# Attention: cosine tiles as two 64-row products in two row groups, and the next stage's weights loaded in the last pair

## What was changed

A cosine tile's two products each take 64 rows: the product of keys 0 to 511 reads partitions 0 to 63, that of keys 512 to 1023 partitions 64 to 127. Eight of the nine plane pairs fit in 64 rows; the ninth, the lowest plane of the queries with the lowest of the keys, is dropped. The query rows are laid in both halves, and the key rows of each half are 512 wide. The clearing by GpSimd and SyncE's wait for it go. A head's cosine rows are loaded by 12 DMAs in place of 6. The loads of the next stage's weights move from ahead of the first pair to ahead of the last.

```diff
-        fk = [take(S // 2).bitcast(BF16) for _ in range(2)]
+        fk = [take(S // 4).bitcast(BF16) for _ in range(2)]
...
         share = take(S)
+        o += S // 2
         prefetched = o
...
         def load_f(sp, g, hh):
             gh = 2 * g + hh
-            for rep in range(3):
-                sp.dma_start(fq[hh][rep * 24:rep * 24 + 24, :],
-                             fq_planes[:, bass.ds(gh, 1), :, :].rearrange("l o d n -> l (o d) n")).then_inc(f_in[hh], 16)
-                sp.dma_start(fk[hh][rep * 24:rep * 24 + 24, :],
-                             fk_planes[rep, bass.ds(gh, 1), :, :].rearrange("o d n -> (o d) n").partition_broadcast(3)).then_inc(f_in[hh], 16)
+            for c in range(2):
+                for rep, n in enumerate((3, 3, 2)):
+                    at = 64 * c + rep * 24
+                    sp.dma_start(fq[hh][at:at + n * NQ, :],
+                                 fq_planes[0:n, bass.ds(gh, 1), :, :].rearrange("l o d n -> l (o d) n")).then_inc(f_in[hh], 16)
+                    sp.dma_start(fk[hh][at:at + n * NQ, :],
+                                 fk_planes[rep, bass.ds(gh, 1), :, c * 512:(c + 1) * 512].rearrange("o d n -> (o d) n").partition_broadcast(n)).then_inc(f_in[hh], 16)
...
-        F_IN, C_IN = 6 * 16, 8 * 16
+        F_IN, C_IN = 12 * 16, 8 * 16
...
-            sp.wait_ge(rows_cleared, 4)
             for hh in range(2):
                 load_f(sp, 0, hh)
             for hh in range(2):
                 load_c(sp, 0, hh)
             load_v(0)
-
+            pair_sp(0, first=True)
+            with sp.Fori(1, PAIRS - 1) as g:
+                pair_sp(g)
             for dst, src in ((w1, rows(t["L0_attn_W1"])), (w2, rows(t["L0_attn_W2"])), (wm, rows(t["L0_attn_Wm"])),
...
-            pair_sp(0, first=True)
-            with sp.Fori(1, PAIRS - 1) as g:
-                pair_sp(g)
             pair_sp(PAIRS - 1, last=True)
...
-            for a in fq + fk:
-                pool.memset(a, 0.0).then_inc(rows_cleared, 1)
...
-                            last = pe.matmul(bank(2 * (u % 2) + c), fq[hh][:, st * P:(st + 1) * P],
-                                             fk[hh][:, c * 512:(c + 1) * 512], start=True, stop=True)
+                            last = pe.matmul(bank(2 * (u % 2) + c), fq[hh][64 * c:64 * c + 64, st * P:(st + 1) * P],
+                                             fk[hh][64 * c:64 * c + 64, :], start=True, stop=True)
```

More of the change, by code:

```diff
@@ L380, in build_program @@
         stage = sem("stage")
-        rows_cleared = sem("rows_cleared")
         score_made = sem("score_made")
```

## What the kernel has to compute

```python
qq = einsum('bnsd,ndq->bnsq', Q, Wc2q) + bc2q     # 8 features per head and row
kq = einsum('bnsd,ndq->bnsq', K, Wc2q) + bc2q
dots = einsum('bnsq,bntq->bnst', qq, kq)
fid = dots / maximum(|qq| * |kq|, 1e-8)           # the cosine
qw = fid * (1.0 + 0.1 * sin(fid * pi))
cw = einsum('bnsd,bntd->bnst', Q, K) / sqrt(32)
aw = 0.5 * qw + 0.5 * cw
heads = einsum('bnst,bntd->bnsd', softmax(aw), V)
```

## The kernel as it stood

| what | value |
|---|---|
| time, median of 3 | 2274.33 us (2274.32 to 2274.57) |
| the profiled execution | 2271.98 us, its span 2270.2 us |
| TensorE matmul busy | 1847.6 us, 81% |
| VectorE / ScalarE busy | 1447.1 us, 64% / 1112.5 us, 49% |
| mean DMA rate | 66 GB/s over the span |
| chain that ended last | TensorE 40%, issue 22%, VectorE 18%, ScalarE 9% |

### Profiler output for the unedited kernel

How to read it: one execution, slowest core, us unless ns; L and a number is a source line. 1 busy time by engine, 2 the same in 40 slices (tenths; PEclk the granted TensorE clock), 3 DMA queues, 4 the chain that set the end, 5 groups by cost and what they waited for, 6 DMA issues and landing times.

```text
span 2270.2 us, 29653 instructions
## 1 busy us (share of the span) xinstructions
PE 1847.6 (81%) x8758; PEld 1084.0 (48%) x8851; DVE 1447.1 (64%) x2605; ACT 1112.5 (49%) x1612; POOL 314.3 (14%) x225
## 2 busy tenths in 40 slices
PE   7965799999999999996699999773988785639883
PEld 5641355555555555554456555532464544425552
DVE  4876688888888888881567776437575646211113
ACT  3545799999999999993111111131414140101113
POOL 0000000000000000000111211023132534322222
PEclk9986899999999999997799999986989797859997
DMA  4643212111121111114401010000010101023445
GB/s 128 174 141 93 95 61 64 63 61 63 64 65 60 63 62 58 59 48 122 125 10 47 9 55 28 18 20 0 19 56 10 66 17 54 25 93 86 101 97 163
DMA packets 183408, 150.00 MB, mean 66 GB/s; under 512 B 88186, under 2 KB 155122, under 8 KB 183351
## 3 DMA queue, kind: packets, MB, share of 16 engines
q1 hardware_dynamic: 174998, 140.67, 20.2%
q0 software_dynamic: 7680, 8.56, 2.0%
q10 hardware_dynamic: 672, 0.07, 0.0%
HBM read 94.95 MB, written 54.44 MB: 66 GB/s over the span
## 4 chain that ended last, share of the span: by engine, by line
PE 40%; issue 22%; DVE 18%; ACT 9%; POOL 5%; SPq 3%; DMA 1%; DVEq 1%; POOLq 0%; ACTq 0%
PE banks L1879 8%; PE banks L2195 5%; PE banks L1824 5%; PE banks L2054 4%; DVE arena L1339 4%; PE banks L1837 4%; ACT arena L955 3%; PE banks L1859 3%; DVE arena L1355 3%; PE banks L2201 2%; DVE arena L1404 2%; POOL x_by_expert L759 2%; ACT arena L934 1%; PE banks L1848 1%; PE banks L2130 1%
## 5 line engine op out<-in xcount | busy, mean ns | idle before, releaser
L1339 DVE SCALAR_TENSOR_TENSOR arena<-arena,banks 128x1024 f32<-128x1024 f32 x256 | 310.1, 1219 | 70.0 <-ACT arena L955 59.3
L1355 DVE CUSTOM_DVE_ANT_0 arena<-arena,banks 128x1024 f32<-128x1024 f32 x256 | 306.9, 1219 | 24.2 <-PE banks L1879 8.6
L969 ACT ACTIVATE arena<-arena 128x1024 f32<-128x1024 f32 x256 | 291.9, 1144 | 21.5 <-DVE arena L1355 19.7
L955 ACT ACTIVATE arena<-banks 128x1024 f32<-128x1024 f32 x256 | 261.5, 1027 | 50.8 <-PE banks L1859 37.4
L1824 PEld LDWEIGHTS banks<-arena 128*128 128x128 f32 x2048 | 231.9, 141 | 91.1 <-issue 64.3
L1824 PE MATMUL banks<-arena 128*128 128x128 f32 x2048 | 270.8, 275 | 3.5 <-ACT arena L934 1.3
L1879 PE MATMUL banks<-arena 128*128 128x512 bf16 x977 | 249.2, 384 | 27.4 <-DVE arena L1355 12.4
L2054 PE MATMUL banks<-arena 128*128 128x512 f32 x448 | 207.3, 624 | 28.4 <-DVE arena L1628 10.1
L934 ACT ACTIVATE arena<-banks 128x512 f32<-128x512 f32 x336 | 191.6, 600 | 12.5 <-PE banks L1824 12.5
L1859 PE MATMUL banks<-arena 128*128 128x512 bf16 x466 | 150.8, 399 | 49.3 <-DVE arena L1339 23.6
L1987 PE MATMUL banks<-arena 128*128 128x512 f32 x384 | 172.6, 600 | 3.4 <-ACT arena L1027 3.4
(11 more groups left out here) (227 smaller groups left out, 2684.1 us busy)
## 6 DMA issues: line engine op xcount, KB each, us to landing
arena<-in_L_attn_x SPq DMA_DIRECT2D x16, 512.0 KB, 5.0
arena<-q_planes SPq DMA_DIRECT2D x64, 128.0 KB
arena<-k_planes SPq DMA_DIRECT2D x64, 128.0 KB
q_planes<-arena SPq DMA_DIRECT2D x16, 384.0 KB, 2.9
k_planes<-arena SPq DMA_DIRECT2D x16, 384.0 KB, 4.3
arena<-q_planes SPq DMA_DIRECT2D x32, 192.0 KB
arena<-k_planes SPq DMA_DIRECT2D x32, 192.0 KB
arena<-fq_planes SPq DMA_DIRECT2D x96, 48.0 KB
```

Of the source, the lines that this page charges most:

```text
L955: act.activation(sn[u % 2], bank(2 * (u % 2), 2), ACT.Sin, scale=SIN_SCALE).then_inc(sin_made, 1)
L969: act.activation(logits[:, u, :], logits[:, u, :], ACT.Exp, scale=-1.0, bias=nmax[:, u:u + 1], accum_out=rsum[:, u:u + 1]).then_inc(exp_ma ...
L1339: dve.scalar_tensor_tensor(out=logits[:, u, :], in0=sn[u % 2], scalar=10.0, in1=bank(2 * (u % 2), 2), op0=ALU.add, op1=ALU.mult).then_inc( ...
L1355: dve.tensor_tensor_reduce(out=logits[:, u, :], in0=logits[:, u, :], in1=bank(2 * (u % 2), 2), scale=1.0, scalar=3.0e38, op0=ALU.add, op1= ...
```

## Measured

Change in run time: +0.74%.

| what | before | after |
|---|---|---|
| time, median of 4 | 2274.45 us | 2292.38 us (2288.78 to 2294.99) |
| ratio of the two | | 1.0074, 95% interval 1.0057 to 1.0091 |
| the profiled execution, its span | 2271.98 us, 2270.2 us | 2293.33 us, 2291.6 us |
| TensorE matmul busy | 1847.6 us | 1829.0 us |

The kernel became slower by 17.9 us. TensorE does less and the time grows, so the question is what took over. The page's chain that ended last, in the kernel after, names it: SyncE's queue (SPq), 3% before, now leads.

What follows compares the result with a forecast made beforehand. It took TensorE as nearly full in steady sine phases, with ScalarE nearly as full. Products -10, start of pair 1 -10.5, added issues +3.5, first sine phase -2: -19, so 2255 us, range 2240 to 2267.

Steps and rivals of the forecast that it cites:

- The two products run side by side, 0.2 us less per tile, 0.7 us per pair: Steady pairs' sine phases: a cosine tile's two products overlap in two row groups; 0.7 us for each of 15 pairs, -10 us.
- The weight loads gone from the start, -10.5 us: Start of pair 1: cosine rows no longer issued behind weight loads; 8.5 us back plus 2 for slow first products.
- the slow start: Start of pair 1: after the pause the clock is granted at 0.50, first products take about twice as long; 2 us.
- The added issues cost +3.5 us, at the start: Stage start: 12 issues per head delay the first tile by 4.5 us, issuing starts about 1 us sooner; +3.5.
- 2 us gained in the first sine phase, at a granted 0.50: First sine phase, granted clock 0.50: ScalarE's and VectorE's loop includes the products, so their saving gives -2 us.
- The weights in the last pair cost nothing: Last pair: weight loads moved there have over 50 us of nearly idle queues, so 0 us.
- The slower case that I named: 256 tiles: no overlap, 64/128-row weight changes stop early weight load; +51 less 9, 2316 us; slower at all 0.04.

## Review

### Why the prediction was wrong

The main cause of the measured outcome: the change doubles the cosine-row DMAs from 6 to 12 per head, all issued by SyncE, whose stream of issues had only 8.8 us to spare in a pair (96.6 us waited in 11 pairs). The 12 more issues of a pair start about 0.9 us apart, 10.8 us. The stream became 53.65 us long with no wait left in it, longer than the 51.82 us that a pair took, and from then on SyncE set the pair: 53.51 us. Issued by GpSimd instead, the same 12 loads per head with the same bytes gave 2248.83 us, 24.9 us faster than before; with SyncE issuing them it was 2292.38. The added loads put into the kernel before, with its old products, made it 2316.74 us. So the full stream is shown from both sides. Not told apart is whether SyncE's own time for an issue or the queue behind it makes the stream that long, as GpSimd's issues go through another queue.

**The two products run side by side, 0.2 us less per tile, 0.7 us per pair: right.** Two 64-row products take 0.39 us where two 128-row ones took 0.59. With GpSimd issuing the loads, and with half of them left out, a pair took 51.08 us in place of 51.82: 0.74 us. By the Trainium skill ("TensorE: Matmul & The Clock Gate", Part 3, on row and column tiling), products in separate row groups run concurrently. The trace agrees: 0.39 for two and 0.387 for one. It is little of the 3.2 us of TensorE work saved in a sine phase, because ScalarE is nearly as full: from 300 to 900 us it was idle 32.7 us before and 25.0 with GpSimd issuing. Of that, its waits for these products, from which I had taken the 0.7, fell only from 12.5 to 9.2 us, so that the size came out so close is partly luck. In the measured kernel this gain was covered by SyncE's stream and didn't show.

**The weight loads gone from the start, -10.5 us: right in mechanism, under-sized.** The stage's start no longer waits for them; moved alone they gave -14.9 us, 13.6 of it by the exponent phase of pair 1. The sine phase of pair 1 fell from 39.9 us (234.32 to 274.19) to 27.3 (233.37 to 260.63), 12.6 us. ScalarE's wait of 8.45 us accounts for most. I had allowed 2 us for the slow start behind it, and 4.2 are left; that all of this is the slow start is my reading and wasn't tested.

**The added issues cost +3.5 us, at the start: this is the step that failed.** I priced 12 issues per head in place of 6 for the first head only and never in a steady pair. I had the price of an issue (0.73 to 0.78 us) and the count; 12 x 0.77 is 9.2 us a pair, more than the 8.8 that SyncE had left. One look at SyncE's own waits would have shown it. A pair took 53.51 us with SyncE issuing the loads and 51.08 with GpSimd, 2.43 us of cost; against the 51.82 of the kernel before, 1.69 us a pair were lost, 23.7 us over 14 pairs. At the start there was a cost that I hadn't counted either: the first tile came 3.0 us later (183.74 against 180.76), about as I said, but the dot-product rows are issued behind the cosine rows, and TensorE waited 7.8 us for them in the first exponent phase. That is enough to explain why the kernel after was only 8.0 us ahead at pair 1 and not the 13.6 of the weights moved alone.

**2 us gained in the first sine phase, at a granted 0.50: right, a little small.** From the first product to the exponent phase it took 23.8 us (183.74 to 207.55) in place of 27.2 (180.76 to 207.91), at the same clock.

**The weights in the last pair cost nothing: right by themselves.** Moved alone, the stretch from the last exponent phase to the next stage stayed at 53.31 us, and with the loads issued by GpSimd it was 53.34. In the measured kernel it was 56.9. There VectorE waited 2.3 us in the last exponent phase for a store of attention rows, which SyncE had issued 5.7 us ahead of that phase (1009.70, 1015.37) and not 12.0 us as with the weights moved alone (974.09, 986.05). TensorE then waited 1.7 us for VectorE, and its next turn of eight took 1.91 us in place of 1.04, at a granted clock of 0.66 (1025 to 1030 us).

**The slower case that I named was the wrong one.** I gave 4% to a slower kernel, and named for it that TensorE loses its early weight load where products of 64 and 128 rows alternate. With those products a pair was 0.74 us shorter once the loads fitted; the slower kernel came from SyncE, whose steady pair my sum never looked at.

The parts add up roughly: -14.9 for the weights, 15 pairs x -0.74 = -11 for the products, +43.0 for the loads as measured alone, together +17; +17.9 was measured. This is a check of size only, since the loads alone were measured with a little more in them (144 more rows per head, not 112) and the parts need not be additive.

### What to carry to other kernels

An engine that only issues DMAs is an engine with a period of its own: in a steady loop, add up its issues and read how long it waits in a turn, and hold every added DMA against that. It doesn't appear in the table of busy time, and before it was full it hardly appeared in the chain (3% of the span, 28% after). A gain on a nearly full engine is worth what the next full engine leaves of it (0.74 of 3.2 us here), and it is worth nothing until the loads that it needs fit; here GpSimd, idle in this stage, could issue them.

### What the runs showed of the hardware

- **Issue time can set the pace of a loop.** The Trainium skill ("DMA: Bandwidth & Descriptors", Issuing engines are not separate DMA queues) says that issuing from several engines saves only the sequencer's time, "which is usually small relative to the DMA itself". In this kernel it isn't small: the DMA engines were 20% busy while SyncE issued without a wait, and moving the 24 issues of a pair to GpSimd was worth 43.6 us (2292.38 to 2248.83). A cosine-row issue took 0.68 to 0.81 us on SyncE in a steady pair, the first one behind a store 4.31, and 0.56 on average on GpSimd.
- **The later issues of a run of large loads stretch.** Of the 16 dot-product-row loads of a pair, the first four took 2.82 us together and each of the last two groups of four, with the same bytes, 7.9 to 8.9 us, at a DMA share of 0.24 (504 to 529 us). Why they stretch isn't shown. Rows count as well as DMAs: a cosine-row load of 16 rows took 0.68 to 0.71 us to issue, one of 24 rows 0.76 to 0.81. Which of the two sets a long stream's length wasn't tried.
- **A wait of 2 us can cost more than itself.** TensorE waited 1.82 us for V's load, and the turn behind it took 1.97 us, where one takes 1.04 to 1.11. Timeline of the kernel after, TensorE alone, then windows around it:

```profile
291.62 1.25 PE L1834 MATMUL banks<-arena 128*32 128x512 f32 x8 [1.82 <-DMA arena<-v_pairs]
292.80 1.97 PE L1821 MATMUL banks<-arena 128*128 128x128 f32 x8
...
296.48 1.09 PE L1821 MATMUL banks<-arena 128*128 128x128 f32 x8
```

```profile
285.00:290.00 5.00, 4.57 (x31) 3.04 (x31) 4.89 (x9) 4.99 (x9) 0.00 (x0) 1.00 0.16 45
290.00:295.00 5.00, 3.38 (x18) 1.84 (x18) 1.54 (x4) 2.90 (x4) 0.00 (x0) 0.74 0.35 90
295.00:300.00 5.00, 4.42 (x31) 2.19 (x30) 4.01 (x5) 3.77 (x6) 0.00 (x0) 0.92 0.22 77
```

The granted clock was full before the wait and 0.74 on average in the stretch with it, so part of that stretch ran at 1.2 GHz.
